# Third layer with the keys on the partitions: row maxima as a 97th row of the scores, division on the accumulated values

## The edit

In the third layer the scores of rows on partitions (`row_max2`) serve the row maxima alone. Four of them are turned into a row (`turn_max2`) and placed, negated, as the 97th row of q; the 97th row of k is one (`place_rows2`). A second set of scores has the keys on the partitions (`score2`), with the maximum already taken off. Two exponentials make the whole and the high part (`exp2`), a subtraction the low part (`low2`); nothing is turned. The values are weighed with undivided probabilities, key step by key step (`weigh2`); the sums over the keys come from matmuls with ones (`denominators2`), are folded and inverted, and the accumulated values are multiplied by them (`finish2`). GpSimd has no part in the third layer any more but the row of ones. q and k are now made ahead of the values, and the first maxima of the fourth layer are issued at other places.

```diff
-LAG = (2, 2, 3)
+LAG = (2, 2)
+RING2 = (4, 5, 2)
+DEN2_BANK = 3
+PROBS2 = 2 * HG
+LEAD2 = 3
...
+        ones2, minus2 = u_hi[ST:ST + 1, 1, :], u_hi[ST:ST + 1, 0, :]
+        q2_max, k2_ones = u_hi[0:ST + 1, 0, :], u_hi[0:ST + 1, 1, :]
+        fold = bq_wide[:, 0, 0, :]
+        def whole2(i):
+            return probs3[(1, 3)[i % PROBS2 // HG]][:, i % HG, :]
+        def ring2(i):
+            return banks[:, RING2[i % len(RING2)], :]
+        def acc2(ch, mt):
+            return banks[:, (6, 0)[ch] + mt, :]
+        def max2_pair(it):
+            return pair(2 * (it % 2) if it < TCH else 0)
+        def weight2(part, i):
+            return turned[:, i // NT, part, i % NT, :]
...
-        UNIT_BANKS = (0, 1, 6, 7)
+        UNIT_BANKS = (6, 7, 0, 1)
...
-        START3 = [("unit", 2), ("unit", 3), ("unit", 4), ("unit", 5), ("first", 0), ("unit", 6), ("first", 1), ("unit", 7), ("first", 2),
-                  ("unit", 8), ("first", 3), ("unit", 9), ("unit", 10)]
+        START3 = [("unit", 2), ("first", 2), ("unit", 3), ("first", 3), ("unit", 4), ("unit", 5), ("first", 4), ("unit", 6), ("first", 5), ("unit", 7),
+                  ("first", 6), ("unit", 8), ("first", 7), ("unit", 9), ("unit", 10)]
...
+            def row_max2(it):
+                if it == 0:
+                    pe.wait_ge(u_lo_done[2], 4)
+                if it == TCH:
+                    pe.wait_ge(rows2_placed, 1)
+                if it >= 2:
+                    pe.wait_ge(max2_done, it - 1 if it < TCH else it)
+                for half in range(NCH):
+                    ins = mm(max2_pair(it)[:, chunk(half)], q2[:, tile(it)], k2[:, chunk(half)], start=True, stop=True)
+                ins.then_inc(max2_made, 1)
+            def turn_max2(ch):
+                pe.wait_ge(max2_done, TCH * (ch + 1))
+                for t in range(TCH):
+                    it = TCH * ch + t
+                    ins = mm(banks[ST:ST + 1, 0, tile(t)], row_max[:, it:it + 1], ident, start=True, stop=True)
+                ins.then_inc(rows2_made, 1)
+            def score2(i):
+                pe.wait_ge(rows2_placed, i // NT + 1)
+                if i == 0:
+                    pe.wait_ge(ones2_placed, 1)
+                    pe.wait_ge(v_lo_done[2], 3)
+                    pe.wait_ge(max2_done, TCH)
+                if i >= len(RING2):
+                    pe.wait_ge(p2_hi, i - len(RING2) + 1)
+                mm(ring2(i), k2_ones[:, tile(i % NT)], q2_max[:, chunk(i // NT)], start=True, stop=True).then_inc(s2_made, 1)
+            def weigh2(ch, mt, keys):
+                if keys[0] == 0:
+                    pe.wait_ge(v_lo_done[2], NT // 2)
+                    if ch:
+                        pe.wait_ge(rows2_placed, NCH)
+                for jt in keys:
+                    i = ch * NT + jt
+                    pe.wait_ge(p2_lo, i + 1)
+                    ins = mm3(acc2(ch, mt), halves(v_both, full, jt, tile(mt)), [weight2(part, i) for part in range(2)], jt == 0, jt == NT - 1)
+                if keys[-1] == NT - 1:
+                    ins.then_inc(acc_made[2], 1)
+            def denominators2(ch, part):
+                if ch:
+                    pe.wait_ge(den2_inverted, ch)
+                pe.wait_ge(p2_hi, ch * NT + (part + 1) * HG)
+                for a in range(HG):
+                    ins = mm(banks[D * a:D * (a + 1), DEN2_BANK, :], ones[:, :], whole2(ch * NT + part * HG + a), start=part == 0, stop=part == 1)
+                ins.then_inc(den2_added, 1)
+            def fold_denominators2(ch):
+                pe.wait_ge(den2_turned, ch + 1)
+                pe.wait_ge(fold_set, 1)
+                mm(banks[:, DEN2_BANK, 0:CH // D], fold, rden3[:, :].rearrange("p (b d) -> p b d", d=D)[:, :, 0], start=True, stop=True).then_inc(den2_folded, 1)
...
-            attend(2)
+            for k in range(4):
+                convolve_u(2, k)
+            convolve_values(2, 0)
+            convolve_values(2, 1)
+            row_max2(0)
+            row_max2(1)
+            convolve_values(2, 2)
+            row_max2(2)
+            row_max2(3)
+            turn_max2(0)
+            convolve_values(2, 3)
+            for i in range(LEAD2):
+                score2(i)
+            for jt in range(NT):
+                if jt < TCH:
+                    row_max2(TCH + jt)
+                elif jt == TCH:
+                    turn_max2(1)
+                weigh2(0, 0, range(jt, jt + 1))
+                weigh2(0, 1, range(jt, jt + 1))
+                score2(jt + LEAD2)
+                if jt == TCH - 1:
+                    denominators2(0, 0)
+            denominators2(0, 1)
+            for jt in range(TCH):
+                weigh2(1, 0, range(jt, jt + 1))
+                weigh2(1, 1, range(jt, jt + 1))
+                score2(NT + jt + LEAD2)
+                if jt == 1:
+                    fold_denominators2(0)
+            for jt in range(TCH, NT):
+                weigh2(1, 0, range(jt, jt + 1))
+                if NT + jt + LEAD2 < 2 * NT:
+                    score2(NT + jt + LEAD2)
+            denominators2(1, 0)
+            denominators2(1, 1)
...
-            weigh(2, 1, 0, range(NT // 2))
-            for n in range(BESIDE):
-                convolve3(n)
-            weigh(2, 1, 0, range(NT // 2, NT))
+            convolve3(0)
+            fold_denominators2(1)
+            convolve3(1)
+            weigh2(1, 1, range(TCH, NT - 1))
+            pe.wait_ge(den2_inverted, NCH)
             first_maxima(0, 0)
-            weigh(2, 1, 1, range(3))
+            weigh2(1, 1, range(NT - 1, NT))
             first_maxima(0, 1)
-            weigh(2, 1, 1, range(3, 6))
-            first_maxima(0, 2)
-            weigh(2, 1, 1, range(6, NT))
-            first_maxima(0, 3)
             for what, n in START3:
                 if what == "unit":
                     convolve3(n)
                 else:
-                    first_maxima(1, n)
+                    first_maxima(n // TCH, n % TCH)
...
+            def place_rows2(ch):
+                act.wait_ge(rows2_made, ch + 1)
+                run(minus2[:, chunk(ch)], banks[ST:ST + 1, 0, :], ACT.Copy, scale=-1.0).then_inc(rows2_placed, 1)
+            def exp2(i):
+                act.wait_ge(s2_made, i + 1)
+                if i >= PROBS2:
+                    act.wait_ge(p2_lo, i - PROBS2 + 1)
+                    act.wait_ge(den2_added, (i - PROBS2) // HG + 1)
+                run(whole2(i), ring2(i), ACT.Exp)
+                run(weight2(0, i), ring2(i), ACT.Exp).then_inc(p2_hi, 1)
...
-            attend(2)
-            split_input(3, 0)
+            for k in range(4):
+                split_u(2, k)
+            for j2 in range(3):
+                split_values(2, j2)
+            place_rows2(0)
+            split_values(2, 3)
+            for i in range(2 * NT):
+                if i == NT:
+                    place_rows2(1)
+                exp2(i)
+                if i == NT + NT - 3:
+                    split_input(3, 0)
...
+            def row_max2(it):
+                dve.wait_ge(max2_made, it + 1)
+                nc.vector.tensor_reduce(row_max[:, it:it + 1], max2_pair(it), AX_X, ALU.max).then_inc(max2_done, 1)
+            def low2(i):
+                dve.wait_ge(p2_hi, i + 1)
+                tt(weight2(1, i), whole2(i), weight2(0, i).bitcast(F32), ALU.subtract).then_inc(p2_lo, 1)
+            def turn_denominators2(ch):
+                dve.wait_ge(den2_added, NT // HG * (ch + 1))
+                nc.vector.transpose(rden3[:, :], banks[:, DEN2_BANK, :]).then_inc(den2_turned, 1)
+            def invert_denominators2(ch):
+                dve.wait_ge(den2_folded, ch + 1)
+                nc.vector.reciprocal(rden_turned[:, :], banks[:, DEN2_BANK, 0:CH // D]).then_inc(den2_inverted, 1)
+                dve.wait_ge(den2_inverted, ch + 1)
+                nc.vector.transpose(rden3[:, :], rden_turned[:, :].unsqueeze(2).to_broadcast([P, CH // D, D])).then_inc(rden2_made, 1)
+            def finish2(ch, mt):
+                dve.wait_ge(rden2_made, ch + 1)
+                dve.wait_ge(acc_made[2], CT * ch + mt + 1)
+                tt(h[:, mt, chunk(ch)], acc2(ch, mt), rden3[:, :], ALU.mult).then_inc(weighted2, 1)
+                dve.wait_ge(weighted2, CT * ch + mt + 1)
+                stt(out=xa[:, mt, chunk(ch)], in0=h[:, mt, chunk(ch)], scalar=o_b[:, 2, mt:mt + 1], in1=xa[:, mt, chunk(ch)],
+                    op0=ALU.add, op1=ALU.add).then_inc(x_new[2], 1)
...
-            attend(2)
-            split_input(3, 0)
+            for k in range(4):
+                split_u(2, k)
+            row_max2(0)
+            split_values(2, 0)
+            row_max2(1)
+            split_values(2, 1)
+            row_max2(2)
+            row_max2(3)
+            split_values(2, 2)
+            split_values(2, 3)
+            for i in range(2 * NT):
+                low2(i)
+                if i < TCH:
+                    row_max2(TCH + i)
+                if i == NT:
```

(80 more changed lines are left out.)

## The computation

```python
q = jnp.einsum('dc,bcn->bnd', Wq, xf) + bq
k = jnp.einsum('dc,bcn->bdn', Wk, xf) + bk[:, None]
scores = jnp.einsum('bnd,bdm->bnm', q, k)
atten = jax.nn.softmax(scores, axis=-1)
v = jnp.einsum('dc,bcn->bdn', Wv, xf) + bv[:, None]
res = jnp.einsum('bcj,bij->bci', v, atten)
out = res.reshape(b, c, h, w) * gamma + x
```

## Baseline

| | |
|---|---|
| median of three runs | 377.1 us |
| the profiled execution's own time | 377.81 us |
| its span, slowest core (8 cores: 367.7 to 376.0) | 376.0 us |
| busy share of the span: TensorE, VectorE, ScalarE, GpSimd | 91%, 58%, 45%, 42% |
| chain that ended last: TensorE, VectorE, ScalarE | 74%, 19%, 3% |

### Its profile

How to read it: one execution, slowest core, us unless ns; L and a number is a source line. 1 busy time by engine, 2 the same in 40 slices (tenths; PEclk the granted TensorE clock), 3 DMA queues, 4 the chain that set the end, 5 groups by cost and what they waited for, 6 DMA issues and landing times.

```text
span 376.0 us, 4607 instructions; the slowest of 8 cores (367.7 to 376.0 us)
## 1 busy us (share of the span) xinstructions
PE 342.1 (91%) x1776; PEld 236.4 (63%) x1776; DVE 219.6 (58%) x361; ACT 168.3 (45%) x301; POOL 156.2 (42%) x92
## 2 busy tenths in 40 slices
PE   0699999999799999998889998789999999999994
PEld 0588877898688787886768866454445445433331
DVE  1634779652566687536696356749986786700114
ACT  1313366320252554314584223436446566578820
POOL 1010455500002556000595340844646577598930
PEclk9999999998879999999869999999999999999999
DMA  6910000000000000000000024548300000000011
GB/s 143 313 55 2 1 0 2 1 2 0 0 2 0 0 2 2 2 0 0 2 0 0 2 53 104 125 101 207 87 1 0 2 1 2 0 3 1 2 56 56
DMA packets 6726, 12.48 MB, mean 33 GB/s; under 512 B 1616, under 2 KB 1808, under 8 KB 6704
## 3 DMA queue, kind: packets, MB, share of 16 engines
q1 hardware_dynamic: 6224, 11.64, 11.6%
q0 software_dynamic: 192, 0.39, 0.4%
q10 hardware_dynamic: 288, 0.15, 0.2%
HBM read 4.80 MB, written 1.05 MB: 16 GB/s over the span
## 4 chain that ended last, share of the span: by engine, by line
PE 74%; DVE 19%; ACT 3%; DMA 2%; issue 1%; SPq 0%; POOL 0%; ACTq 0%; DVEq 0%
PE banks L365 31%; PE banks L640 8%; PE banks L651 8%; PE banks L612 5%; PE banks L487 5%; PE banks L658 4%; DVE half_max L1175 4%; DVE half_max L1163 4%; DVE row_max L1067 4%; PE banks L438 3%; DVE full_max L1070 2%; DMA xa<-in_x 2%; PE banks L678 2%; DVE turned L1078 2%; PE banks L381 1%; PE banks L441 1%
## 5 line engine op out<-in xcount | busy, mean ns | idle before, releaser
L1163 DVE TENSOR_REDUCE half_max<-banks 128x1 f32<-128x512 f32 x96 | 59.4, 681 | 19.8 <-PE banks L612 19.8
L365 PE MATMUL banks<-turned,v_hi 128*128 128x512 f32 x192 | 61.7, 403 | 0.0
L920 POOL TENSOR_TENSOR rden<-den,neg_one 128x1 f32<-128x1 f32 x24 | 13.0, 540 | 93.9 <-ACT probs L777 93.8
L640 PE MATMUL banks<-turned 97*128 97x512 f32 x128 | 48.3, 422 | 0.3 <-ACT h L878 0.3
L922 POOL TENSOR_TENSOR probs<-probs,rden 128x1024 f32<-128x1024 f32 x24 | 45.4, 1893 | 1.9
L612 PE MATMUL banks<-turned 96*128 96x512 f32 x96 | 39.7, 418 | 2.6 <-ACT probs3b L857 1.4
L640 PEld LDWEIGHTS banks<-turned 97*128 97x128 f32 x128 | 23.2, 189 | 27.9 <-issue 11.7
L365 PEld LDWEIGHTS banks<-turned,v_hi 128*128 128x128 f32 x192 | 35.9, 193 | 7.6 <-issue 0.7
L777 ACT ACTIVATE probs<-banks,bias 128x1024 f32<-128x1024 f32 x24 | 26.8, 1116 | 29.8 <-DVE bias L1071 25.4
L1078 DVE TENSOR_TENSOR turned<-banks,turned 128x512 fp32r<-128x512 f32 x48 | 31.0, 684 | 13.6 <-ACT turned L783 13.6
L365 PE MATMUL banks<-turned,v_lo 128*128 128x512 f32 x96 | 38.2, 398 | 0.0
(11 more groups left out here) (165 smaller groups left out, 636.1 us busy)
## 6 DMA issues: line engine op xcount, KB each, us to landing
raw<-in_w SPq DMA_DIRECT2D x4, 512.0 KB, 10.4
turned<-u_lo SPq DMA_DIRECT2D x24, 64.0 KB, 2.0
turned<-v_lo SPq DMA_DIRECT2D x12, 128.0 KB, 2.3
turned<-v_hi SPq DMA_DIRECT2D x12, 128.0 KB, 2.3
turned<-u_hi SPq DMA_DIRECT2D x18, 64.0 KB, 2.0
xa<-in_x SPq DMA_DIRECT2D x4, 256.0 KB, 5.2
out<-xa SPq DMA_DIRECT2D x4, 256.0 KB, 2.5
raw<-in_w SPq DMA_DIRECT2D x1, 768.0 KB, 12.0
```

Of the source, the lines that this page charges most:

```text
L365: ins = mm(dst, lhs[i], rhs[j], start=first and n == 0, stop=last and n == 2)
L640: mm(dst, stacks[g][1][0:ST + 1, jt // TCH, hd, tile(jt % TCH)], stacks[g][0][0:ST + 1, ch, hd, :], start=True, stop=True).then_inc(ring3_ ...
L1163: nc.vector.tensor_reduce(half_max[:, n % 2, m // NCH, m % NCH:m % NCH + 1], max_bank(c), AX_X, ALU.max).then_inc(max3_done, 1)
```

## Forecast, written ahead of the run

TensorE bounds from the first weighing to the rounds, then a TensorE and VectorE loop. Rounds start at 224 to 225, not 219.8, and end near 251, about 4 us later: 377.1 + 4 = 381 us, range 374.0 to 385.5.

## Measured

The edit cost 3.7% of the run time.

The kernel became slower: 391.3 us (390.6 to 391.4, four runs), as against 377.3 us before on the same chip, a ratio of 1.0369 with a 95% interval of 1.0341 to 1.0397. That is 14 us more. The prediction was 381.0 us, in a range of 374.0 to 385.5. In some executions the cores of one die run at a lower clock and take longer; the times here are of the other executions, of which the third experiment has only one.

A forecast was written before the change was run, and what follows sets the result against it.

The forecast's parts named there:

- The direction: Whole kernel: slower, 381.0 us; chances slower 0.58, within 0.5% 0.20, faster 0.22.
- The second part: First weighing to first round of maxima: 33.8 us on TensorE, perhaps 1 us of waits; rounds start at 224 to 225.
- The first weighing at about 189 to 191 us: Third layer: needs only four maxima reductions of 1.24 us, a turned row, score, exponentials, subtraction; some 8 us sooner.
- 33.8 us of work on TensorE: Before the rounds: key steps 21.3, scores 3.0, row maxima 1.8, sums 4.3, units 2.8, turning and folding 0.6 us.
- The sums over the keys: TensorE between first weighing and first round: four sums of denominators at 1.07 each, 4.3 us.
- The turned maxima and the folding: TensorE between first weighing and first round: turning and folding together 0.6 us.
- The clock: No term for lost clock in the stretch; the 374 us case had TensorE keep its full clock.
- Eight rounds in about 26.5 us: Fourth layer's first maxima with multiply, bias and split between rounds one and two: 26.5 us against 27.4, ending near 251.
- the rounds lose the weighing beside them: Fourth layer's first maxima: three rounds ran under weighing before; now nearly all eight come behind it.

The follow-up runs named there:

- the third experiment: Changed kernel with two more low parts made ahead of the inverting, finishing steps spread behind later ones, the split moved behind the loop: 385.8 us, single execution.

## Afterwards

### Why the prediction was wrong

The direction was right, the size was not: 381.0 us was forecast, 391.3 measured. The prediction cut the stretch in three: the way to the third layer's first weighing, the way from there to the first round of first maxima, and the eight rounds. The second part failed, and what the clock lost was in no part.

- **The first weighing at about 189 to 191 us, some 8 us sooner: nearly right.** Without the turning it comes 21.9 us after the first q and k matmul, a mean over the eight cores, where it came after 28.1 us before. That is 6.1 us won, some 2 us less than forecast; on the slowest core it starts at 192.0.
- **33.8 us of work on TensorE, with perhaps 1 us of waits, from there to its first matmul of the rounds: this step failed.** Even on the four cores that kept the full clock these 34.8 us were 39.8: 3.9 us of waits and 36.0 us of work. Most of the miss is the 1 us for waits. The folding, inverting and multiplying of the first chunk stand on VectorE between the low parts that TensorE needs for weighing the second, and TensorE waits 1.67 and 1.49 us for single low parts behind them. With this chain put back alone, without the sums, the kernel took 385.5 us against 380.5 without any division, 1.52 points of the time before, or 5.7 us. With the inverting and the finishing steps moved behind later low parts, and the split for the next layer moved behind the loop, the same way took 37.6 us. The other 2.2 us are work that was put too low. The sums over the keys are not in it: they were put at 4.3 us and cost 4.1 to 4.4 (384.3 us with the sums alone). The turned maxima and the folding are, put at 0.6 us where the chain of waits shows 1.15 (0.88, 0.14 and 0.13); the rest was not traced to single terms.
- **The clock was put at nothing, and cost every core about 2 us.** On four of the eight cores the mean granted clock was 0.76 to 0.77 of 2.4 GHz over some 15 us of the second chunk, part of it at 1.2 GHz, behind the wait of 1.67 us. On the other four it was 1.00 there and 0.88 over the 29 us of the rounds, where TensorE stands and waits again. Those four reach the rounds about 2 us sooner, and their rounds take about 2 us longer. Why a core falls into one group or the other is not shown: the wait of 1.67 us is the same in both. Without the division all eight cores had a granted clock of 1.00 from the first weighing through to the first round.
- **Eight rounds in about 26.5 us: right where the clock held.** From TensorE's first matmul to the end they took 26.7 us on four cores, and 28.9 on the four that lost clock there. That the rounds lose the weighing beside them was priced right as well: the kernel before with the rounds put late, and nothing else changed, took 381.6 us, 1.0% more. With eight steps weighed between the rounds in the changed kernel only about 2 us came back (389.2 us), since TensorE then waited in the loop instead.

So the main cause of the loss is the division on the accumulated values. Without it the changed kernel took 380.5 us, with it 391.3: 10.8 of the 14 us, give or take 2. It moved sums that ScalarE had given with the exponential, and a division that GpSimd had done, onto the two engines that the stretch hangs on. By the traces about 4 us of it are the sums as work on TensorE, about 4 us a chain through VectorE ahead of what TensorE and the rounds wait for, and about 2 us clock. The other 3 us are what is left when the earlier start is set against a second set of scores, the turned maxima and the late rounds; the late rounds alone, tried in the kernel before, cost 3.8. How these parts divide within the changed kernel was not tried one by one.

### What to carry to other kernels

Before moving work off an engine that is not the bound, ask which engine gets it and what stands behind it in that engine's order. A short chain through two engines (sum, turn, fold, invert, multiply) is not priced by its busy time: put it in the order of each engine and see which operand of the bounding engine comes behind it. An earlier start is worth only what the stretch after it does not take back; here 6.1 us were won and 18.7 lost between the first weighing and the next stage. Sums that ScalarE gives with its exponential (0.2 us a row tile before, for reading them out) were cheaper here than matmuls on the engine that is already the bound (about 4 us for the layer).

### What the runs showed of the hardware

A fall of TensorE's clock can follow a short wait. In the kernel with the folding, inverting and multiply but without the sums, the matmuls behind a wait of 1.67 us came to start 0.42 us apart (212.63 and 213.05; granted clock 0.52 over 6 us), where 48 of them took 11.0 us, 0.23 each, in the kernel before at the full clock. The Trainium skill, "TensorE: Matmul & The Clock Gate", section "Wait — 56ns, not 53.3ns?", gives 426.7 and 215.7 ns start to start for 512 columns at the two clocks of 1.2 and 2.4 GHz; the trace agrees at the lower one, and is some 6% above at the higher. The fall does not follow every such wait: in the changed kernel four cores ran at a mean of 0.76 to 0.77 over some 15 us behind the same wait, and the other four kept 1.00 there.

Six matmuls of weighing took 1.38 us in the chain behind a single score (L587), but 1.59 us right behind the sums on 32 columns (L608) and 1.58 behind the turned maxima (L575). This chain of waits of the changed kernel shows both:

```profile
200.23 0.99 PE banks L608 x8
201.23 0.88 PE banks L575 x8
202.10 1.58 PE banks L394 x6
...
207.82 1.38 PE banks L394 x6
209.20 0.23 PE banks L587
209.43 0.99 PE banks L608 x8
210.42 1.59 PE banks L394 x6
```

So a group of narrow matmuls came with about 0.2 us beyond its own time here. The Trainium skill, "TensorEngine Tiling (Array Packing)", section "Key Properties", says that a change of the tiling mode drains the engine; the 0.2 us fit that, but no run here tells it from another cause. Turning four maxima into a row, a result on one partition only, took nearly as long as a sum over the keys of four tiles on 32 columns each: 0.88 us against 0.99.
